# Masking a block of attention scores with one 128-row product in place of two 64-row products

## The chip, the cores and the metric

The kernel runs on 8 cores of one Trainium2 chip. The time is device time of the slowest core, in microseconds. Every core does the same program on its own data: four batches, two halves each (eight heads of the attention, and 512 of the 1024 output rows).

## The reference, cut to what matters

```python
def attn(x, Wq, bq, Wk, bk, Wv, bv, proj):          # x: (4, 1024, 128), 16 heads of 64
    scale = sqrt(64)
    q = einsum('bse,hde->bhsd', x, Wq) + bq
    k = einsum('bse,hde->bhsd', x, Wk) + bk
    v = einsum('bse,hde->bhsd', x, Wv) + bv
    scores = einsum('bhsd,bhtd->bhst', q, k) / scale
    scores = where(triu(ones(s, s), 1), -inf, scores)    # no query sees a later key
    att = softmax(scores) / scale
    z = einsum('bhst,bhtd->bhsd', att, v)
    return z.reshape(b, s, h * dh) @ proj                # the reference's own reshape, without a transpose
x = layernorm(x + attn(x, ...))
x = layernorm(x + moe(x, ...))                           # 16 experts, the best 2, and a shared one
```

## The kernel before

A core has eight heads in four head pairs (NPAIR, n = 0 to 3) and eight query tiles of 128 rows (QT, qt = 0 to 7). A step g is one head pair and query tile, a turn is one head of a step; there are 64 turns. Because of the causal mask, the scores of query tile qt are 128 x (qt + 1)*128 keys.

The main loop on TensorE (from L715) goes over the turns. In each it issues the transposes of the probabilities of four turns ago (L570), the scores of this turn (L561), parts of the weighted values of a step further back (L592), and what shares one bank of PSUM: the projections of the values and of the next head pair, the output projection (L613) and some small products (L643). In some turns ("late", L716) the scores come last. The order is written out by hand in the tables at the top; engines meet through semaphores only. The queue of each engine is in order.

Scores are float32 products in three parts (high by high, high by low, low by high). A head has 64 columns, so a score product contracts 64 rows and uses half of TensorE's 128. In query tiles 0 to 3 (L522) the two heads of a step go to the two halves of the rows, at once; in tile 0 of head pairs 1 to 3 each head goes by itself. In tiles 4 to 7 (L540) each head goes by itself, its keys cut into two parts, one for each half of the rows, from swapped copies of queries and keys.

After the scores comes the mask (L513): a product of an identity and a triangle of -3e38 in bfloat16, which adds the triangle to the last 128 columns of the score tile. It too contracts 64 rows at a time: version 0 of identity and triangle covers one half of the diagonal block, version 1, shifted by 64 rows, the other half. So each head takes two such products, one over 128 columns and one over 64. In the pairs the two heads use different halves of the rows; for a single head both products run on rows 64 to 127. The last of them raises scores_done. VectorE's row maxima wait for it (L930), then ScalarE's exponentials wait for these (L800), and the next scores into the same tile wait for the exponentials (L528, L548). GpSimd normalises the rows (L349), TensorE transposes them (64-row products too, L586), ScalarE and VectorE copy them out of PSUM (L767).

By shape, TensorE has 64 rows x 128 columns for scores, mask and transposes; 128 x 64 for the weighted values (L606); 128 x 128 for the projections, the output projection and nearly all of the experts' work.

GpSimd makes the identities and triangles at the start (L357), before it splits the weights of the values (L390), for which it waits on a DMA. TensorE waits for these constants once, at step 0 (L534).

Of the kernel before, what the change touches and what calls it, by code (L numbers as in the profile page):

```python
# [18 lines left out]
BF16 = mybir.dt.bfloat16  # L19
U32 = mybir.dt.uint32  # L20
ALU = mybir.AluOpType
# [4 lines left out]
P = 128  # L26
BANK = 512
B, S, E = 4, 1024, 128
H, DH = 16, 64
# [89 lines left out]
def at_least(engine, semaphore, value):  # L119

    if value > 0:
        engine.wait_ge(semaphore, value)
# [8 lines left out]
def layer(nc, d, out):  # L131
    with ExitStack() as ctx:
        def sb(name, shape, dt=F32):
            return ctx.enter_context(nc.sbuf_tensor(name, shape, dt))
# [4 lines left out]
        def sem(name):  # L139
            return ctx.enter_context(nc.semaphore(name))  # L140
# [34 lines left out]
        zt = [sb("zt", [P, 2, BANK]), pt[:, :, 0, QT - 2:QT].rearrange("p h k i q -> p h (k i q)")]  # L175
        zs = sb("zs", [P, HP, 2, DH])
        ident = sb("ident", [P, P])
        hide = sb("hide", [P, 2, 2, P], BF16)
        identb, maskb = hide[:, 0, 0], hide[:, 0, 1]


        zeros = sb("zeros", [P, BANK], BF16)
# [46 lines left out]
        zeroed, blank, consts, gs_hi, gs_split = (  # L229
            sem("zeroed"), sem("blank"), sem("consts"), sem("gs_hi"), sem("gs_split"))  # L230
# [6 lines left out]
        scores_done, max_done, exp_done, rinv_done, probs_done = (  # L237
            sem("scores_done"), sem("max_done"), sem("exp_done"), sem("rinv_done"), sem("probs_done"))
# [15 lines left out]
        def keys_below(g):  # L254

            return (g % QT + 1) * DH

        def score_tile(g, h):
            c0 = (g % 2) * BANK if g % QT < HALF else BANK - keys_below(g)
            return ps_s[:, h, c0:c0 + (g % QT + 1) * P]  # L260
# [30 lines left out]
        with nc.Block() as block:  # L291
# [56 lines left out]
            def _(pool):  # L348
# [8 lines left out]
                def constants():  # L357
                    def ones_where_equal(x, base):
                        return nc.gpsimd.affine_select(out=x, in_=x, compare_op=ALU.not_equal, fill=1.0, base=base,
                                                       pattern=[[-1, P]], channel_multiplier=1)  # L360

                    def masked_after(x, base):
                        return nc.gpsimd.affine_select(out=x, in_=x, compare_op=ALU.is_ge, fill=MASKED, base=base,
                                                       pattern=[[-1, P]], channel_multiplier=1)

                    ident2, mask2 = hide[:, 1, 0], hide[:, 1, 1]
                    nc.gpsimd.memset(ident[:, :], 0.0)
                    nc.gpsimd.memset(hide[:, :, :, :], 0.0).then_inc(blank, 1)
                    pool.wait_ge(blank, 1)

                    ones_where_equal(ident[:, :], 0)
                    ones_where_equal(ident2, -DH)
                    masked_after(maskb, 0)
                    masked_after(mask2, -DH).then_inc(blank, 1)
                    pool.wait_ge(blank, 2)

                    ones_where_equal(ident2, DH)
                    nc.gpsimd.affine_select(out=mask2, in_=mask2, compare_op=ALU.is_ge, fill=0.0, base=-DH,
                                            pattern=[[0, P]], channel_multiplier=1).then_inc(blank, 1)
                    nc.gpsimd.tensor_copy(identb, ident[:, :])  # L380
                    pool.wait_ge(blank, 3)
                    masked_after(mask2, DH).then_inc(consts, 1)
                    nc.gpsimd.memset(epst[:, :, :], EPS)
                    nc.gpsimd.memset(mhalf[:, :, :], -0.5)
                    nc.gpsimd.memset(sel[:, :, :].bitcast(F32), 0.0)
                    nc.gpsimd.memset(cT[:, :, :].bitcast(F32), 0.0)
                    nc.gpsimd.iota(iota[:, :, :, :], pattern=[[0, 2 * TT], [1, NE]], base=0, channel_multiplier=0,
                                   allow_small_or_imprecise_dtypes=True).then_inc(consts, 1)
# [49 lines left out]
                def deviation(which, t0, t1, var, done, eps_added, steps):  # L438
# [6 lines left out]
                                            ALU.pow).then_inc(steps, 1)  # L445

                constants()
                split_attention_weights()
                for g in range(STEPS):
# [20 lines left out]
            def _(pe):  # L470
# [39 lines left out]
                    three_products(v_bank(t), [xs[:, i, t * P:(t + 1) * P] for i in range(2)],  # L510
                                   [wv[:, i, :] for i in range(2)]).then_inc(m_filled, 1)

                def hide_future(tile, half, version):  # L513

                    rows = slice(half * DH, (half + 1) * DH)
                    first = 0 if half == version else DH
                    last = nc.tensor.matmul(tile[:, first:P], hide[rows, version, 0, :], hide[rows, version, 1, first:P],  # L517
                                            start=False, stop=version == 1)
                    if version == 1:
                        last.then_inc(scores_done, 1)  # L520

                def scores_of_pair(g, heads=(0, 1)):  # L522

                    n, qt = divmod(g, QT)
                    w = (qt + 1) * P
                    hi, lo = qk[:, n % 2, 0], qk[:, n % 2, 1]
                    rows = [slice(0, DH), slice(DH, P)]
                    at_least(pe, exp_done, 2 * g - 2 if qt > 0 else 2 * g + heads[-1] - 1)  # L528
                    pe.wait_ge(m_freed, M_OF["qk", n, 1] + 1)
                    for i, (x, y) in enumerate(((hi, hi), (hi, lo), (lo, hi))):  # L530
                        for h in heads:
                            nc.tensor.matmul(score_tile(g, h), x[rows[h], 0, qt * P:(qt + 1) * P],  # L532
                                             y[rows[h], 1, 0:w], start=i == 0, stop=False)
                    if g == 0:  # L534
                        pe.wait_ge(consts, 1)
                    for version in range(2):
                        for h in heads:
                            hide_future(score_tile(g, h)[:, w - P:w], h, version)

                def scores_of_head(g, h):  # L540

                    n, qt = divmod(g, QT)
                    w, below = (qt + 1) * P, keys_below(g)
                    rows = [slice(0, DH), slice(DH, P)]
                    keys = [slice(0, below), slice(below, w)]
                    own, other = qk[:, n % 2], kq[:, n % 2]
                    source = [own, other] if h == 0 else [other, own]
                    pe.wait_ge(exp_done, 2 * g + h - 1)  # L548
                    if qt == HALF:
                        pe.wait_ge(m_freed, M_OF["qk", n, 3] + 1)  # L550
                        pe.wait_ge(swapped, 64 * (n + 1))
                    for i, (x, y) in enumerate(((0, 0), (0, 1), (1, 0))):
                        for s in range(2):
                            nc.tensor.matmul(score_tile(g, h)[:, keys[s]],  # L554
                                             source[s][rows[s], x, 0, qt * P:(qt + 1) * P],
                                             source[s][rows[s], y, 1, keys[s]],
                                             start=i == 0, stop=i == 2 and s == 0)
                    for version in range(2):
                        hide_future(score_tile(g, h)[:, w - P:w], 1, version)

                def scores(turn):  # L561
                    g, h = divmod(turn, 2)
                    if g % QT >= HALF:
                        scores_of_head(g, h)
                    elif g > 0 and g % QT == 0:
                        scores_of_pair(g, [h])
                    elif h == 0:
                        scores_of_pair(g)
# [580 lines left out]
def build_program(shapes):  # L1149
    nc = bass.Bass("TRN2", target_bir_lowering=False)  # L1150
    inputs = {name: nc.dram_tensor(name, shape, F32, kind="ExternalInput").ap() for name, shape in shapes.items()}
    out = nc.dram_tensor("out", (T_OUT, E), F32, kind="ExternalOutput").ap()
    layer(nc, inputs, out)
    return nc
# [39 lines left out]
```

## Time and profile before

| what | value |
|---|---|
| median of 3 runs | 181.95 us (180.9 to 182.97) |
| the profiled execution | 181.71 us |
| its span on the slowest core (core 0) | 180.1 us |
| spans of the eight cores | 178.0 to 180.1 us |
| granted TensorE clock, mean of the cores | 0.987 to 0.996 |
| busy TensorE / VectorE / ScalarE / GpSimd | 90% / 67% / 58% / 46% |
| mask products | 128 (64 over 128 columns, 64 over 64 columns) |

The span goes from the first to the last instruction of the slowest core; the execution's time has 1.6 us around it. Starts and lengths in the order of time are in microseconds; the end of a matmul is modelled, its start is not, so distances between starts are the better measure. A line in the order of time can hold several equal instructions (x4): its start is that of the first, its length goes to the end of the last. A window that begins inside such a group shows only the rest of it.

### The profile page before, as it was taken

Reading aid. Unit: us, or ns where it says so; the run is one execution under the profiler, and the core shown is the slowest. Engines: PE = TensorE matmul, PEld = TensorE weight load, DVE = VectorE, ACT = ScalarE, POOL = GpSimd, SP = SyncE. Lnnn points to the kernel's source line nnn. Section 1 sums busy time; section 2 is a strip of 40 time slices with the busy share of each in tenths; the row PEclk is TensorE's granted clock in tenths of the full one; section 3 lists DMA queues with packets and bytes.
Section 4 is the critical chain, followed back from the end, with each engine's and each line's share of the span. In section 5 each row is a group of like instructions: output and inputs, shape, how many; then the busy total and the mean of one; then the engine's idle time right before and its main releaser. Section 6 shows DMA issues by size and latency. Waiting matters only on the chain.

```text
span 180.1 us, 5382 instructions; the slowest of 8 cores (178.0 to 180.1 us)
## 1 busy us (share of the span) xinstructions
PE 162.0 (90%) x1668; PEld 118.9 (66%) x1668; DVE 121.2 (67%) x316; ACT 104.6 (58%) x250; POOL 82.6 (46%) x126
## 2 busy tenths in 40 slices
PE   5679998999999899999989999999999996898790
PEld 2346576667567766765776666678677785797690
DVE  1488978886747688574778858576884615448853
ACT  3543488785758478665846866585698805026200
POOL 7499334443725345422443578979677000100303
PEclk9999999999999999999999999999999998799998
DMA  5849983203608000370720018040000004000000
GB/s 106 232 95 233 275 303 85 71 0 78 159 13 206 21 4 0 63 177 0 172 69 0 4 36 197 5 118 5 0 4 0 4 14 102 2 0 4 18 15 29
DMA packets 15323, 13.13 MB, mean 73 GB/s; under 512 B 9280, under 2 KB 11200, under 8 KB 15296
## 3 DMA queue, kind: packets, MB, share of 16 engines
q1 hardware_dynamic: 13952, 12.27, 27.4%
q10 hardware_dynamic: 1344, 0.53, 1.1%
q8 instruction: 14, 0.23, 0.5%
q14 instruction: 13, 0.11, 0.2%
HBM read 4.14 MB, written 0.26 MB: 24 GB/s over the span
## 4 chain that ended last, share of the span: by engine, by line
PE 76%; issue 6%; DVE 5%; ACT 4%; DMA 3%; POOL 2%; ACTq 1%; SPq 1%; POOLq 0%; DVEq 0%
PE ps_z L606 20%; PE ps_t L586 12%; PE ps_s L554 10%; PE ps_m L474 9%; PE ps_s L532 6%; PE ps_m L618 5%; PE ps_s L474 4%; PE ps_t L707 3%; DMA raw<-w_v 3%; ACT probs L806 2%; PE ps_s L517 2%; PE ps_z L474 1%; DVE negmax L932 1%; DVE qk L916 1%; POOL split L393 1%
## 5 line engine op out<-in xcount | busy, mean ns | idle before, releaser
L354 POOL TENSOR_SCALAR probs<-probs,rinv 128x128 f32<-128x128 f32 (+7 forms) x64 | 47.6, 747 | 53.4 <-DVE rinv L938 53.4
L932 DVE TENSOR_REDUCE negmax<-ps_s 128x1 f32<-128x128 f32 (+7 forms) x64 | 48.2, 753 | 13.0 <-PE ps_s L517 12.8
L806 ACT ACTIVATE probs<-ps_s,negmax 128x128 f32<-128x128 f32 (+7 forms) x64 | 47.7, 745 | 6.0 <-DVE negmax L932 5.1
L606 PE MATMUL ps_z<-pt,v 128*64 128x256 f32 (+1 forms) x320 | 38.4, 368 | 0.5 <-DVE pt L783 0.4
L781 ACT COPY pt<-ps_t 128x384 f32<-128x384 f32 (+5 forms) x48 | 23.0, 479 | 24.7 <-PE ps_t L586 24.5
L783 DVE COPY pt<-ps_t 128x384 f32<-128x384 f32 (+5 forms) x48 | 26.5, 553 | 13.9 <-PE ps_t L586 13.9
L586 PEld LDWEIGHTS ps_t<-ident,probs 64*128 64x128 f32 x576 | 23.6, 139 | 9.4 <-issue 8.1
L586 PE MATMUL ps_t<-ident,probs 64*128 64x64 f32 x576 | 28.9, 229 | 0.1
L554 PE MATMUL ps_s<-kq 64*128 64x320 f32 (+3 forms) x96 | 26.0, 376 | 1.9 <-ACT probs L806 1.8
L606 PEld LDWEIGHTS ps_z<-pt,v 128*64 128x64 f32 x320 | 20.9, 136 | 10.1 <-issue 1.8
L554 PE MATMUL ps_s<-qk 64*128 64x320 f32 (+3 forms) x96 | 26.2, 379 | 0.4 <-ACT probs L806 0.2
L441 POOL TENSOR_TENSOR veps<-mv,epst 128x1 f32<-128x1 f32 x8 | 1.5, 190 | 34.6 <-DVE mv L950 17.5
L554 PEld LDWEIGHTS ps_s<-kq 64*128 64x128 f32 x96 | 15.1, 186 | 3.0 <-issue 2.7
L554 PEld LDWEIGHTS ps_s<-qk 64*128 64x128 f32 x96 | 15.1, 186 | 2.7 <-issue 2.5
L474 PE MATMUL ps_m<-split 128*128 128x512 f32 x48 | 15.3, 427 | 0.9 <-POOL split L395 0.6
L532 PE MATMUL ps_s<-qk 64*128 64x128 f32 (+3 forms) x96 | 13.5, 346 | 0.8 <-DVE qk L916 0.6
L517 PE MATMUL ps_s<-hide 64*128 64x128 bf16 (+1 forms) x128 | 13.4, 208 | 0.0
L938 DVE RECIPROCAL rinv<-rowsum 128x1 f32<-128x1 f32 x64 | 10.0, 156 | 4.4 <-ACT probs L806 3.7
L474 PE MATMUL ps_s<-xn,split 128*128 128x256 f32 x84 | 12.1, 290 | 0.8 <-DVE probs L1034 0.8
L806 ACT ACTIVATION_READ_ACCUMULATOR probs<-ps_s,negmax 128x1 f32 x64 | 12.8, 200 | 0.0
L532 PEld LDWEIGHTS ps_s<-qk 64*128 64x128 f32 x96 | 8.8, 186 | 5.1 <-issue 4.7
L474 PEld LDWEIGHTS ps_s<-xn,split 128*128 128x128 f32 x84 | 10.6, 188 | 1.7 <-issue 1.5
(133 smaller groups left out, 209.3 us busy)
## 6 DMA issues: line engine op xcount, KB each, us to landing
kq<-qk SPq DMA_DIRECT2D x8, 512.0 KB, 6.2
kq<-qk SPq DMA_DIRECT2D x8, 256.0 KB, 3.6
raw<-w_gate_up SPq DMA_DIRECT2D x2, 512.0 KB, 7.3
zs<-zt SPq DMA_DIRECT2D x8, 128.0 KB, 2.4
zs<-pt SPq DMA_DIRECT2D x6, 128.0 KB, 2.4
pw<-proj SPq DMA_DIRECT2D x1, 512.0 KB, 7.7
wd<-w_down SPq DMA_DIRECT2D x1, 512.0 KB, 6.3
raw<-w_qk SPq DMA_DIRECT2D x1, 384.0 KB, 6.6
```

Source lines behind the costliest of these rows:

```text
L354: nc.gpsimd.tensor_scalar(row, row, rinv[:, h, g % RING:g % RING + 1], SCALE, ALU.mult, ALU.mult).then_inc(probs_done, 1)
L474: last = nc.tensor.matmul(bank, a[x], b[y], start=i == 0, stop=i == 2 and not open_end)
L517: last = nc.tensor.matmul(tile[:, first:P], hide[rows, version, 0, :], hide[rows, version, 1, first:P], start=False, stop=version == 1)
L532: nc.tensor.matmul(score_tile(g, h), x[rows[h], 0, qt * P:(qt + 1) * P], y[rows[h], 1, 0:w], start=i == 0, stop=False)
L554: nc.tensor.matmul(score_tile(g, h)[:, keys[s]], source[s][rows[s], x, 0, qt * P:(qt + 1) * P], source[s][rows[s], y, 1, keys[s]], start=i ...
L586: last = nc.tensor.transpose(ps_t[:, half, at:at + DH], probs[rows, head, g % RING, kt * P:(kt + 1) * P], ident[rows, rows])
L606: last = nc.tensor.matmul(ps_z[h * DH:(h + 1) * DH, i0 * P:2 * P], v[:, kt, cols], pt[:, h, gm % 2, kt, i0:2, :].rearrange("p i q -> p (i ...
L781: nc.scalar.copy(dst, src).then_inc(evac_act, 1)
L783: nc.vector.tensor_copy(dst, src).then_inc(evac_dve, 1)
L806: nc.scalar.activation(probs[:, h, g % RING, 0:w], score_tile(g, h), ACT.Exp, bias=negmax[:, h, g % RING:g % RING + 1], accum_out=rowsum[: ...
L932: nc.vector.tensor_reduce(negmax[:, h, g % RING:g % RING + 1], score_tile(g, h), AX.X, ALU.max, negate=True).then_inc(max_done, 1)
L938: nc.vector.reciprocal(rinv[:, h, g % RING:g % RING + 1], rowsum[:, h, g % RING:g % RING + 1]).then_inc(rinv_done, 1)
```

## The change

Identity and triangle become one pair of 128 x 128 bfloat16 tiles. The mask of a head is one product that contracts all 128 rows, over all 128 columns, in place of two products of 64 rows. The shifted identity and triangle, and the instructions of GpSimd that made them, are gone. The order of the work around it stays.

```diff
-        hide = sb("hide", [P, 2, 2, P], BF16)
-        identb, maskb = hide[:, 0, 0], hide[:, 0, 1]
+        hide = sb("hide", [P, 2, P], BF16)
...
-                    ident2, mask2 = hide[:, 1, 0], hide[:, 1, 1]
                     nc.gpsimd.memset(ident[:, :], 0.0)
-                    nc.gpsimd.memset(hide[:, :, :, :], 0.0).then_inc(blank, 1)
+                    nc.gpsimd.memset(hide[:, :, :], 0.0).then_inc(blank, 1)
                     pool.wait_ge(blank, 1)
 
                     ones_where_equal(ident[:, :], 0)
-                    ones_where_equal(ident2, -DH)
-                    masked_after(maskb, 0)
-                    masked_after(mask2, -DH).then_inc(blank, 1)
-                    pool.wait_ge(blank, 2)
-
-                    ones_where_equal(ident2, DH)
-                    nc.gpsimd.affine_select(out=mask2, in_=mask2, compare_op=ALU.is_ge, fill=0.0, base=-DH,
-                                            pattern=[[0, P]], channel_multiplier=1).then_inc(blank, 1)
-                    nc.gpsimd.tensor_copy(identb, ident[:, :])
-                    pool.wait_ge(blank, 3)
-                    masked_after(mask2, DH).then_inc(consts, 1)
+                    ones_where_equal(hide[:, 0], 0)
+                    masked_after(hide[:, 1], 0).then_inc(consts, 1)
...
-                def hide_future(tile, half, version):
-
-                    rows = slice(half * DH, (half + 1) * DH)
-                    first = 0 if half == version else DH
-                    last = nc.tensor.matmul(tile[:, first:P], hide[rows, version, 0, :], hide[rows, version, 1, first:P],
-                                            start=False, stop=version == 1)
-                    if version == 1:
-                        last.then_inc(scores_done, 1)
+                def hide_future(tile):
+
+                    nc.tensor.matmul(tile, hide[:, 0], hide[:, 1], start=False, stop=True).then_inc(scores_done, 1)
...
-                    for version in range(2):
-                        for h in heads:
-                            hide_future(score_tile(g, h)[:, w - P:w], h, version)
+                    for h in heads:
+                        hide_future(score_tile(g, h)[:, w - P:w])
...
-                    for version in range(2):
-                        hide_future(score_tile(g, h)[:, w - P:w], 1, version)
+                    hide_future(score_tile(g, h)[:, w - P:w])
```

## Rows read from the trace of the kernel before

**Rows 1.** The page, busy engines and TensorE's granted clock in 40 slices.

```profile
PE 162.0 (90%) x1668; PEld 118.9 (66%) x1668; DVE 121.2 (67%) x316; ACT 104.6 (58%) x250; POOL 82.6 (46%) x126
...
PEclk9999999999999999999999999999999998799998
```

**Rows 2.** The page, the chain that ended last, shares of the span by engine.

```profile
PE 76%; issue 6%; DVE 5%; ACT 4%; DMA 3%; POOL 2%; ACTq 1%; SPq 1%; POOLq 0%; DVEq 0%
```

**Rows 3.** The waits: who waited for whom, us in total, times, longest.

```profile
DVE negmax L932 <- PE ps_s L517: 12.8, 23, 1.3
...
PE ps_s L554 <- ACT probs L806: 2.0, 7, 0.3
```

**Rows 4.** Order of time on GpSimd: start, length, operation, idle before and releaser.

```profile
3.66 0.28 POOL L380 CAST hide<-ident 128x128 bf16<-128x128 f32 x1
...
8.47 1.73 POOL L393 TENSOR_SCALAR split<-raw 128x512 fp32r<-128x512 f32 x1 [2.70 <-DMA raw<-w_v]
```

**Rows 5.** Order of time on TensorE: projections within and between shapes (rows*columns).

```profile
12.30 0.40 PE L474 MATMUL ps_m<-split 128*128 128x512 f32 x1
12.53 0.86 PE L474 MATMUL ps_z<-split 128*128 128x512 f32 x3
...
17.74 0.96 PE L474 MATMUL ps_z<-split 128*128 128x512 f32 x3
18.54 0.87 PE L474 MATMUL ps_m<-split 128*128 128x512 f32 x3
...
29.76 0.39 PE L474 MATMUL ps_m<-split 128*128 128x512 f32 x1
30.08 0.53 PE L586 MATMUL ps_t<-ident,probs 64*128 64x64 f32 x10
```

**Rows 6.** Order of time on TensorE: tiles 0 (second head) and 1, head pair 1.

```profile
42.60 0.26 PE L517 MATMUL ps_s<-hide 64*128 64x64 bf16 x2
42.66 0.68 PE L586 MATMUL ps_t<-ident,probs 64*128 64x64 f32 x15
43.15 0.36 PE L532 MATMUL ps_s<-qk 64*128 64x256 f32 x1
...
43.59 0.29 PE L517 MATMUL ps_s<-hide 64*128 64x128 bf16 x4
43.81 0.87 PE L606 MATMUL ps_z<-pt,v 128*64 128x256 f32 x8
```

**Rows 7.** Order of time on TensorE: a pair (tile 2), a single head (tile 6).

```profile
46.79 0.26 PE L517 MATMUL ps_s<-hide 64*128 64x128 bf16 x4
46.98 0.44 PE L606 MATMUL ps_z<-pt,v 128*64 128x256 f32 x2
...
31.12 0.26 PE L517 MATMUL ps_s<-hide 64*128 64x64 bf16 x2
31.31 0.44 PE L606 MATMUL ps_z<-pt,v 128*64 128x256 f32 x2
```

**Rows 8.** Order of time on TensorE: tile 4, head pair 1, both heads.

```profile
54.63 0.26 PE L517 MATMUL ps_s<-hide 64*128 64x64 bf16 x2
54.68 0.58 PE L586 MATMUL ps_t<-ident,probs 64*128 64x64 f32 x11
55.21 0.38 PE L554 MATMUL ps_s<-kq 64*128 64x320 f32 x1
...
55.77 0.26 PE L517 MATMUL ps_s<-hide 64*128 64x64 bf16 x2
55.95 0.96 PE L474 MATMUL ps_m<-split 128*128 128x512 f32 x3
```

**Rows 9.** Order of time on VectorE and TensorE: waits in tiles 5 and 7.

```profile
57.99 0.96 DVE L932 TENSOR_REDUCE negmax<-ps_s 128x1 f32<-128x768 f32 x1 [0.85 <-PE ps_s L517]
...
58.73 0.41 PE L554 MATMUL ps_s<-kq 64*128 64x384 f32 x1 [0.35 <-ACT probs L806]
...
68.60 0.46 PE L554 MATMUL ps_s<-kq 64*128 64x512 f32 x1 [0.30 <-ACT probs L806]
```

## The prediction, made before the changed kernel was run

> **What bounds the kernel now.** I read the profile in this order: the busy lines and the clock line of the page, the chain of work that ended last, the list of waits, then the order of time on TensorE around every kind of mask product. TensorE is busy 90% of the span and runs at the full level of 2.4 GHz from the start to near the end [rows 1]; the chain goes through it for 76% of the span [rows 2]. So in the attention part a nanosecond added to TensorE is a nanosecond of the end, unless TensorE stands still shortly after for some other reason. The reader should look for those places. In the middle heads they are few: around the query tiles 4, 5 and 7 TensorE waits some 0.1 to 0.4 us for ScalarE [rows 8, 9], 2.0 us in seven waits over the whole span [rows 3]. VectorE in turn waits for the mask products 23 times, 12.8 us in all [rows 3], because the last of them releases the row maxima; only where nothing else covers it does that reach the end.
>
> **The price of a change of shape.** The 64x128 products (scores, mask, transposes) use half of the array's rows; the projections are 128x128; the weighted values are 128x64. Within one shape, two 512-column products start 0.23 us apart (12.30 and 12.53). From the last projection to a transpose, another shape, it is 0.32 us (29.76 to 30.08): **leaving a shape costs 0.09 us**. Three projections that come after 64-row work need 0.80 us (17.74 to 18.54) where three at the pace of 0.23 need 0.70: **the first full-precision weight load of the new shape costs 0.10 us more** [rows 5]. Between scores, mask and transposes, all 64x128, neither is paid: at 42.60 the mask starts and at 42.66 the transposes are already running [rows 6].
>
> The Trainium skill, "TensorEngine Tiling (Array Packing)", Key Properties, says that changing the tiling mode, as opposed to the tile, drains the engine; "TensorE: Matmul & The Clock Gate", Step-by-step: what each phase is for, gives some 128 cycles for a drain, an estimate of 0.053 us at 2.4 GHz. With that figure for each of the 38 changes of shape that come on top in (a), (b) and (d), the sum below would be about 1.2 us instead of 2.6; the rows have 0.09 and decide.
>
> **The change, part by part.** The 64 score blocks are masked in 51 groups: 13 pairs (both heads at once; four products before, two after) and 38 single heads (two before, one after). Every group follows 64x128 scores, so now each pays 0.09 us ahead of its mask. What follows decides the rest. A mask product of 128 columns is 128/2.4 GHz = 0.053 us, which I take as 0.06; its bf16 load I take as hidden, against at most 0.05 exposed.
>
> (a) Pairs ahead of weighted values, 9 (query tiles 1 to 3 of head pairs 1 to 3). Today from the first mask product to the weighted values 0.22 us (43.59 to 43.81) or 0.19 (46.79 to 46.98) [rows 6, 7], because the two halves of the array work side by side. After: 0.09 + 0.06 + 0.15, the last being the distance from a last mask product to the weighted values (31.12 + 0.26 - 0.22 = 31.16, to 31.31 [rows 7], with 0.22 for a 128-column product). That is 0.30: +0.08 to +0.11 each, up to 0.05 more with the load exposed. Sum 0.95 (0.87 to 1.32).
>
> (b) Singles ahead of weighted values, 11 (tile 6, and the first head of tile 0). Today 0.19 (31.12 to 31.31 [rows 7]), after 0.09 + 0.15 = 0.24: +0.05 each, 0.6 in all (0.45, as tile 0 may come out even, to 1.1 with 0.05 of load exposed).
>
> (c) Groups ahead of 128x128 work, 17. The change of shape was paid behind the mask and is now paid ahead of it, and the projection's load can run while the mask product streams. Today 0.18 (55.77 to 55.95 [rows 8]) + 0.10 entry = 0.28; after 0.09 + 0.06 + 0 to 0.10 = 0.15 to 0.25: a gain of 0.03 to 0.13. It counts in the 6 singles (tile 7 and the last head pair) where TensorE doesn't wait afterwards anyway, at 0.08 each: -0.5 (-0.8 to -0.2). In the others the next scores wait for ScalarE; the four pairs at the start come out near 0.
>
> (d) Groups ahead of transposes, 14 singles. Today the mask runs on one half of the array while the transposes begin on the other. After, the array changes shape twice: 0.09 + 0.06 + 0.09 + 0.05 for the first transposes' load = 0.29, against 0.06 (42.60 to 42.66): **+0.23 each**. In tile 0, second head (3), the next scores follow at 43.15 with no wait [rows 6]: 0.7 (0.6 to 0.85). In tile 4 (4) twelve transposes from 54.63 are through by about 55.05 and the next scores start at 55.21 [rows 8], so 0.14 of the 0.23 could be absorbed; but ScalarE and VectorE wait for the same transposes, so I take 0.7 (0.36 to 0.92). In tile 5 (4) the next scores wait 0.35 us for ScalarE at 58.73 and hide the extra array time; what remains is that VectorE's maximum at 57.99, which has waited 0.85 us for the mask [rows 9], starts later by 0.09 + 0.06 - 0.08 = 0.07, and the next projection's inputs hang on it in three head pairs: 0.2 (0 to 0.4). In tile 7 (3) the wait of 0.30 for ScalarE at 68.60 covers it [rows 9]: 0, and 0.7 if that cover is gone.
>
> (e) GpSimd: four selects and a cast of 0.28 us each (3.66 is the cast; the selects stand around it), half of a memset and two waits of its own fall away. It stands idle for 2.70 us until the DMA of the value weights lands ahead of 8.47 [rows 4]; that transfer hides the edit: 0. If it landed before the constants were done, up to 1.4 us of the start could be gained; the row excludes that. No DMA, no semaphore count and no wait of another engine changes; nobody is queued behind a new wait, as there is none.
>
> **Sum:** 0.95 + 0.6 - 0.5 + 0.7 + 0.7 + 0.2 + 0 + 0 = **+2.6 us** (2.65) on the profiled execution's 181.71 us (span 180.1 and 1.6 around it), so 184.3. The median of the runs is 0.24 above that execution: **184.5 us**. Adding the low ends gives +1.5, the high ends without tile 7's cover +4.4.
>
> **The rivals.**
> Faster: a change of shape costs nothing here, because the drain is time that the mask needs anyway. Then each of the 38 singles drops one 64-column product, worth 0.04 us (of the two that take 0.26 the second, 0.22 long, starts 0.04 after the first [rows 7]), the pairs stay equal, and the six of (c) lose their 0.10 of entry: -1.5 - 0.6 = -2.1 us, 179.8. It decides if the mask product starts less than 0.04 us after its usual place. For it: bf16 products with a short load have no switch in the trace that isn't followed by a full-precision one. Against: mask to weighted values pays 0.15 where the product needs 0.06, and it leaves from bf16 [rows 7]. The Trainium skill, "TensorE: Matmul & The Clock Gate", LDWEIGHTS (loading the stationary operand), says that 32 rows load as slowly as 128, so that a product of half the rows saves nothing; by that alone one for two is a gain. The trace shows the halves working side by side in pairs [rows 6]. Chance 0.06.
>
> Hidden: the added time vanishes in the stalls around tiles 4, 5 and 7 [rows 3, 9]. Of the sum only (a) to (c) remain, and of (a) two thirds, 0.6 + 0.6 - 0.5: +0.7, 182.6. For it: waits of 0.35 and 0.30 close behind two of them [rows 9]. Against: those waits are for work that itself waits for TensorE's earlier scores, so it moves along. Chance 0.17.
>
> Dearer: the later maxima lengthen the loop from scores over VectorE and ScalarE back to the next scores in all single heads; 32 groups in tiles 4 to 7 lose 0.07 more each, 2.2, and tile 7's cover goes: 2.6 + 2.2 + 0.7 = +5.5, 187.4. For it: VectorE waits on masks 23 times [rows 3]. Against: TensorE has other work behind most of them. Chance 0.08.
>
> The forecast keeps 0.69.
>
> **How the numbers follow.** The time is that of the forecast, its own range 183.4 to 186.3. The range reaches to part of the hidden case and of the dearer one: 182.7 to 186.4. About 1% (1.8 us) can be told from no change. Slower by more: the forecast except its lowest end, 0.63, and the dearer case, 0.08: 0.71, with 0.06 of the forecast below the bound of 183.8. Within 1%: 0.06 + 0.17 = 0.23. Faster: 0.06, as 179.8 is 1.2% below 181.95.
>
> **What would show it.** Mask products: 64, 128 rows. From the last score product to the mask some 0.09 us more than now in all groups; ahead of transposes in tile 0 about 0.29 us from end of scores to the first transpose; after a mask the projections' first product no longer 0.10 us longer than the others. TensorE's busy share stays or falls while the span grows. Wrong if masks start right behind the scores, or if the stalls ahead of scores in tiles 4 and 7 shrink by what was added.

## The result, and the profile after

The changed kernel takes 184.94 us (median of 4 runs, 184.49 to 185.13); the kernel before, on the same occasion, 182.46 us. The ratio is 1.0141 (95% interval 1.0091 to 1.0192): slower, near the 184.5 us of the forecast. Ratios, ranges and counts of cores in this document leave out executions in which one die ran over 1% longer at a lower clock, or that were over 1.5% above the fastest of their kernel. The profiled execution took 185.13 us, its slowest core's span is 183.5 us.

The page's busy engines, TensorE's granted clock in 40 slices and the chain that ended last, of the changed kernel:

```profile
PE 167.2 (91%) x1604; PEld 118.2 (64%) x1604; DVE 121.5 (66%) x316; ACT 104.2 (57%) x250; POOL 81.2 (44%) x121
...
PEclk9999999999999999999999999999999998799998
...
PE 77%; ACT 6%; issue 5%; DVE 4%; DMA 4%; ACTq 1%; POOL 1%; SPq 0%; POOLq 0%; DVEq 0%
```

There are 64 products fewer than in [rows 1], and TensorE is busy 5 us longer, 91% of the span in place of 90%. The chain is still TensorE's [rows 2].

The order of time on TensorE in tiles 0 (second head), 1 and 2 of head pair 1, which answers to [rows 6] and the pair of [rows 7]:

```profile
43.33 0.55 PE L516 MATMUL ps_s<-qk 64*128 64x128 f32 x3
43.81 0.23 PE L504 MATMUL ps_s<-hide 128*128 128x128 bf16 x1
43.97 0.71 PE L568 MATMUL ps_t<-ident,probs 64*128 64x64 f32 x16
44.49 0.60 PE L516 MATMUL ps_s<-qk 64*128 64x256 f32 x6
45.03 0.28 PE L504 MATMUL ps_s<-hide 128*128 128x128 bf16 x2
45.24 0.44 PE L588 MATMUL ps_z<-pt,v 128*64 128x256 f32 x2
...
47.59 0.79 PE L516 MATMUL ps_s<-qk 64*128 64x384 f32 x6
48.31 0.29 PE L504 MATMUL ps_s<-hide 128*128 128x128 bf16 x2
48.53 0.44 PE L588 MATMUL ps_z<-pt,v 128*64 128x256 f32 x2
```

The scores that stand ahead of these masks in the kernel before:

```profile
42.21 0.55 PE L532 MATMUL ps_s<-qk 64*128 64x128 f32 x3
...
46.16 0.79 PE L532 MATMUL ps_s<-qk 64*128 64x384 f32 x6
```

The reader sees both changes of shape. In tile 0 the mask starts 0.48 us after the scores' start (0.39 before), and the first transposes 0.16 us after the mask, where they began 0.06 after it in [rows 6]; from there to the next scores it is 0.52 us instead of 0.49. That is 0.09 + 0.10 + 0.03 = 0.22 us. In tile 2 the mask comes 0.72 us after the scores' start (0.63 before) and the weighted values 0.22 us after the mask (0.19 in [rows 7]): 0.12 us.

Tile 6 and the second head of tile 7, which answer to the single of [rows 7] and the projection of [rows 8]:

```profile
67.22 0.23 PE L504 MATMUL ps_s<-hide 128*128 128x128 bf16 x1
67.38 0.44 PE L588 MATMUL ps_z<-pt,v 128*64 128x256 f32 x2
...
71.45 0.23 PE L504 MATMUL ps_s<-hide 128*128 128x128 bf16 x1
71.49 0.94 PE L463 MATMUL ps_m<-split 128*128 128x512 f32 x3
72.36 0.34 PE L568 MATMUL ps_t<-ident,probs 64*128 64x64 f32 x4
```

Out of the mask's shape it takes 0.16 us (67.22 to 67.38), though the weighted values use all 128 rows too; into a projection, the same shape, 0.04 us.

Where the 2.2 us of the attention arose is best read from the starts of the first score products of the stages, as medians of the eight cores (they lie within 0.1 us of each other):

| stretch | before | after | difference |
|---|---|---|---|
| tile 4 of head pair 0 to head pair 1 | 15.56 | 15.73 | +0.17 |
| head pair 1 | 31.91 | 32.70 | +0.79 |
| head pair 2 | 32.05 | 32.83 | +0.78 |
| head pair 3, to the last scores | 30.20 | 30.64 | +0.44 |

The start, up to tile 4, differs from core to core by 1.5 to 1.9 us, in part with the landing of the values' weights (GpSimd begins to split them between 7.4 and 9.4 us), and can't be told apart. The end, from the last scores to the last product, comes in two lengths, in these profiles and in those of the experiments: 40.2 to 40.8 us, and 41.5 to 42.2 us. Two cores before and five after show the long one; the experiments take that up.

### The profile page after: what moved, and what is told of

Read it like the earlier page. It is cut to its first block, busy times and chain, and to the rows that moved or that the text cites. A ratio compares the mean times of both kernels' runs of the same rounds, so it can differ in the third digit from the quotient of the medians.

```text
span 183.5 us, 5244 instructions; the slowest of 8 cores (179.9 to 183.5 us)
## 1 busy us (share of the span) xinstructions
PE 167.2 (91%) x1604; PEld 118.2 (64%) x1604; DVE 121.5 (66%) x316; ACT 104.2 (57%) x250; POOL 81.2 (44%) x121
## 4 chain that ended last, share of the span: by engine, by line
PE 77%; ACT 6%; issue 5%; DVE 4%; DMA 4%; ACTq 1%; POOL 1%; SPq 0%; POOLq 0%; DVEq 0%
PE ps_z L588 20%; PE ps_t L568 12%; PE ps_s L537 9%; PE ps_m L463 7%; PE ps_s L516 6%; PE ps_m L600 5%; PE ps_s L463 4%; PE ps_s L504 4%; ACT probs L788 4%; DMA raw<-xT 4%; PE ps_t L689 3%; PE ps_z L463 2%; DVE qk L898 1%; PE ps_t L479 1%; ACTq L286 1%
## 5 line engine op out<-in xcount | busy, mean ns | idle before, releaser
L568 PE MATMUL ps_t<-ident,probs 64*128 64x64 f32 x576 | 28.2, 231 | 0.1
L568 PEld LDWEIGHTS ps_t<-ident,probs 64*128 64x128 f32 x576 | 21.8, 138 | 9.9 <-issue 8.2
L537 PEld LDWEIGHTS ps_s<-qk 64*128 64x128 f32 x96 | 15.1, 186 | 3.0 <-issue 2.8
L504 PEld LDWEIGHTS ps_s<-hide 128*128 128x128 bf16 x64 | 5.1, 96 | 12.4 <-issue 11.4
L504 PE MATMUL ps_s<-hide 128*128 128x128 bf16 x64 | 12.4, 227 | 0.0
```

Source lines behind the costliest of these rows:

```text
L504: nc.tensor.matmul(tile, hide[:, 0], hide[:, 1], start=False, stop=True).then_inc(scores_done, 1)
L537: nc.tensor.matmul(score_tile(g, h)[:, keys[s]], source[s][rows[s], x, 0, qt * P:(qt + 1) * P], source[s][rows[s], y, 1, keys[s]], start=i ...
L568: last = nc.tensor.transpose(ps_t[:, half, at:at + DH], probs[rows, head, g % RING, kt * P:(kt + 1) * P], ident[rows, rows])
```

## The experiments

**Three parts of the change, each by itself.** Theory: a mask costs the changes of the array's shape around it, so its price depends on what follows. Rival (columns): a product over all rows takes the whole array for its columns, wherever it stands. The identity and the triangle of version 0 are already full 128-row tiles, so a group can be switched over by a condition:

```diff
+                def whole_rows(g, heads):
+                    n, qt = divmod(g, QT)
+                    h = heads[-1]
+                    return (n == 0 and qt < HALF) or (qt in (4, 5, 7) and h == 1) or (n == NPAIR - 1 and qt == 7)
...
+                    if whole_rows(g, heads):
+                        for h in heads:
+                            hide_at_once(score_tile(g, h)[:, w - P:w])
+                        return
...
```

hide_at_once is the product of the changed kernel. The condition above is that of the first part; the others name the groups ahead of transposes and ahead of weighted values.

> The 128-row mask stands only in the 17 groups that are followed by a 128x128 product (the pairs at the start, the second heads of tiles 4, 5 and 7, both heads of tile 7 in the last head pair); the other 34 groups keep the two 64-row products. From the first score product of head pair 1 to that of head pair 2 the kernel before needs 31.90 us and the changed one 32.71. Shape theory (a mask costs what the changes of the array's shape around it cost, so it depends on what follows): the change of shape only moves from behind the mask to ahead of it and the projection's load hides behind the mask: 31.8 in that stretch, about -0.4 us in the whole kernel. Rival, column theory (a product over all 128 rows takes the whole array for its 128 columns, wherever it stands, so the 2.0 us that the attention lost spread evenly over 51 groups, 0.04 each): 32.0 in that stretch (3 groups), +0.7 us in the whole kernel.

Measured: 31.82 us in head pair 1 (31.91 before), 32.01 in 2, 30.02 in 3, together with head pair 0's 15.48 us they are 0.39 us less than before; ratio 0.9983 (0.9949 to 1.0017). TensorE's order of time in tile 7 of this kernel:

```profile
72.23 0.23 PE L520 MATMUL ps_s<-hide 128*128 128x128 bf16 x1
72.27 0.94 PE L474 MATMUL ps_m<-split 128*128 128x512 f32 x3
```

The projection starts 0.04 us after the mask. Same change, opposite sign: the column theory, which has +0.7 us here, falls. The whole time can't tell 0.2% from nothing; the stretches can.

> The 128-row mask stands only in the 14 groups that are followed by transposes (64x128). Shape theory: two changes of shape on top in each; head pair 1 loses 0.25 to 0.33 in tile 0, some 0.06 in each of tiles 4 and 5 and nothing in tile 7, so the stretch from head pair 1 to 2 takes 32.3 us, the whole kernel +1.2 to +1.4 us. Column theory: 4 groups of 0.04 in that stretch, 32.06; +0.55 us in the whole kernel.

Measured: 32.21 us in head pair 1, in all stretches +1.02 us; ratio 1.0060 (1.0028 to 1.0092). TensorE in tile 0:

```profile
43.51 0.23 PE L520 MATMUL ps_s<-hide 128*128 128x128 bf16 x1
43.67 0.71 PE L603 MATMUL ps_t<-ident,probs 64*128 64x64 f32 x16
```

Again 0.16 us from mask to transposes, and +0.19 us from the second head of tile 0 to tile 2, against +0.07 in tile 4, +0.05 in tile 5 and nothing in tile 7. The column theory's 32.06 is off. The shape theory's number was too high by 0.1, and its +1.2 us and more for the whole kernel by some 0.2: it had 0.25 us and more in tile 0, which lost 0.22, and of these tile 1 gave back 0.04.

> The 128-row mask stands only in the 20 groups that are followed by weighted values (128x64). Shape theory: one change of shape on top in each: pairs +0.09 to +0.13, singles +0.06; the stretch from head pair 1 to 2 takes 32.4 us; +1.2 us in the whole kernel. Column theory: 6 groups of 0.04 in that stretch, 32.14; +0.8 us in the whole kernel. By either the three parts add up to the changed kernel's +0.81 in that stretch if they do not hide each other.

Measured: 32.43 us in head pair 1, in all stretches +1.59 us; ratio 1.0127 (1.0051 to 1.0203). In head pair 1: +0.07 in the first head of tile 0, +0.10 over tile 0's second head and tile 1, +0.23 in tiles 2 and 3, +0.13 in tile 6. The shape theory's 32.4 us is met, its +1.2 us for the whole kernel was too low. The three parts give -0.09 + 0.30 + 0.52 = +0.73 in that stretch, the whole change +0.79, so they do not hide each other there. Over all stretches -0.39 + 1.02 + 1.59 = +2.22 us, and the change +2.18.

**The changed kernel again.**

> The changed kernel as it is, on the same chip as the three parts. The stretch from head pair 1 to 2: 32.7 us on all cores. Whole kernel: if the part of the loss that stood behind the last score product (1.25 us as a median of the cores) is due to the change, it shows again on most cores and the ratio is 1.014 or more; if it is the chance of the clock's fall to its lower level after the wait of TensorE near the end, as many cores as in the kernel before show it and the ratio is 1.009 to 1.013.

Measured: 32.69 us in head pair 1; ratio 1.0121 (1.0049 to 1.0194). Two of the eight cores show the long end, as many as before, and the attention's 2.18 of 181.71 us are 1.2%: it is nearly the whole of the change. That the change has no part in the long end is not shown. In the profiles, a core whose clock fell ahead of the kernel's last few us has a mean granted clock of 0.990 or less, every other core 0.993 or more. Over all executions the clock is 0.990 or less on 114 of 520 cores of the kernel before (the three occasions of the experiments) and on 24 of 64 of the changed kernel (both studies), so it fell more often there; why is open. The mean span of a core is 2.4 us longer (181.5 against 179.1 us), of which the stretches account for 2.2.

**One 64-row product per head.** As many mask products as after, in the shape of before. The second product of each head is left out, so half of each diagonal block stays unmasked:

```diff
-                                            start=False, stop=version == 1)
-                    if version == 1:
-                        last.then_inc(scores_done, 1)
+                                            start=False, stop=True)
+                    last.then_inc(scores_done, 1)
...
-                    for version in range(2):
-                        for h in heads:
-                            hide_future(score_tile(g, h)[:, w - P:w], h, version)
+                    for h in heads:
+                        hide_future(score_tile(g, h)[:, w - P:w], h, h)
...
-                    for version in range(2):
-                        hide_future(score_tile(g, h)[:, w - P:w], 1, version)
+                    hide_future(score_tile(g, h)[:, w - P:w], 1, 1)
```

> Each head's mask is one 64-row product over 128 columns, on the half that it uses now (the second product of each head, which covers the other half of the diagonal block, is left out, so half of the block stays unmasked). As many mask products as in the changed kernel, no change of shape. Shape theory: every stretch gets shorter or stays; single heads save the 0.04 us of the left-out 64-column product where TensorE does not wait; the stretch from head pair 1 to 2 goes from 31.90 to 31.6 to 31.8, the whole kernel -0.4 to -1 us. Column theory: the number of products and their 128 columns matter, the shape does not; the stretch is as in the changed kernel but for the pairs, which still work side by side: some 32.2, whole kernel +0.8 us.

Measured: 31.66 us in head pair 1, in all stretches -0.84 us; ratio 0.9964 (0.9931 to 0.9998). TensorE in tiles 0 and 1:

```profile
43.14 0.23 PE L517 MATMUL ps_s<-hide 64*128 64x128 bf16 x1
43.22 0.71 PE L583 MATMUL ps_t<-ident,probs 64*128 64x64 f32 x16
...
44.15 0.26 PE L517 MATMUL ps_s<-hide 64*128 64x128 bf16 x2
44.34 0.44 PE L603 MATMUL ps_z<-pt,v 128*64 128x256 f32 x2
```

Transposes follow the mask after 0.08 us, not 0.16. With the number of products held at the changed kernel's, the shape alone makes 32.70 - 31.66 = 1.04 us in this stretch; in the pairs that includes that the two products, on different halves of the rows here, can no longer work side by side. The dropped product was worth 0.03 us in nearly every step, and nothing in three of them.

**A second 128-row product beside each mask.**

```diff
                 def hide_future(tile):
 
+                    nc.tensor.matmul(tile, hide[:, 0], zeros[:, 0:P], start=False, stop=False)
                     nc.tensor.matmul(tile, hide[:, 0], hide[:, 1], start=False, stop=True).then_inc(scores_done, 1)
```

> The changed kernel with one more 128-row product of 128 columns (identity by zeros) ahead of each mask product, so one product more per head and no change of shape more. Shape theory: the product itself costs its 128 columns, 0.053 to 0.066 us, where TensorE does not wait: against the changed kernel's 32.70 us from head pair 1 to 2 at most 16 x 0.06 = 1.0 us more, and some 0.75 as tiles 4, 5 and 7 hide part: 33.4 to 33.5; per mask that is a third of the 0.15 to 0.23 us that a 128-row mask between 64-row products brought. Column theory (all of a mask's price is its product): the loss of the change is doubled, +0.8 us in that stretch at equal steps in every group, in tile 0 +0.2 us once more.

Measured: 33.41 us in head pair 1, +0.72 against the changed kernel's 32.69; ratio 1.0294 (1.0223 to 1.0365).

```profile
44.46 0.23 PE L504 MATMUL ps_s<-zeros,hide 128*128 128x128 bf16 x1
44.52 0.22 PE L505 MATMUL ps_s<-hide 128*128 128x128 bf16 x1
44.67 0.71 PE L569 MATMUL ps_t<-ident,probs 64*128 64x64 f32 x16
```

By the sum of the stretch both theories are near (33.4 to 33.5 us, and +0.8); tile 0 tells them apart: each of its heads loses 0.06 us, not 0.2. The product itself costs some 0.06 us per mask in every step of head pair 1 but three: the second heads of tiles 4 and 5 and the first of tile 7. In those three steps it adds 0.00. That is a map of where TensorE sets the pace: in 13 of the 16 masks of this head pair, 13 x 0.055 = 0.72.

**The end of the kernel.** TensorE waits 1.6 to 1.8 us for VectorE behind the first step of the experts' down products (four products). The windows of two cores of the changed kernel from 153 to 158 us (busy times, then the granted clock, the DMA share and GB/s), core 1 first, then core 4:

```profile
153.00:158.00 5.00, 4.37 (x26) 4.21 (x24) 1.43 (x6) 0.00 (x0) 0.70 (x2) 0.66 0.01 3
...
153.00:158.00 5.00, 4.01 (x36) 3.85 (x35) 2.50 (x9) 0.00 (x0) 0.76 (x2) 1.00 0.02 5
```

One core has 0.66, a part of the stretch at 1.2 GHz, the other stays at 2.4 GHz. To fill the wait:

```diff
                 for k in range(2):
                     down(0, k)
+                    if k == 0:
+                        for _ in range(7):
+                            nc.tensor.matmul(ps_m[:, :], zeros[:, 0:P], zeros[:, :], start=True, stop=True)
                     expert_weights(0, k + 3)
```

> The kernel before, with seven bfloat16 products of zeros (128x128, 512 columns) put into the 1.7 us in which TensorE waits for VectorE near the end, behind the first two down products; their bank of PSUM is free there. Theory of the clock: in part of the cores of every run the granted clock is at its lower level for a while after that wait, 1.1 to 1.6 us longer from the last scores to the end, and the slowest core nearly always is such a core; with the wait filled all cores show the short end (40.4 us from the last score product to the last product) and the kernel takes 180.6 to 181.2 us, ratio 0.992 to 0.996. Rival: the cores differ for another reason (the transfers that come back at that time): no change, or +0.2 us if the products stand in the way.

> The changed kernel with the same seven products. Theory of the clock: what is left against the kernel before with the products is the attention's loss alone, 0.8 us in head pair 1, 0.8 in 2, 0.4 in 3 and 0.1 to 0.2 in 0: +2.0 to +2.2 us, ratio 1.011 to 1.012 between the two, with a narrower spread than without the products. Rival (part of the change's loss arises behind the last scores): +3 us.

> 128-row masks only in the 17 groups ahead of 128x128 products, and the seven products. If both effects stand, it beats both kernels: 0.3 to 0.4 us below the kernel before with the products, 1 to 1.6 us below the kernel before, ratio 0.990 to 0.995. If the clock's fall has another cause: ratio 0.997 to 0.999, as without the products.

The first of them, the kernel before with the fill, on core 0:

```profile
148.67 1.67 PE L739 MATMUL ps_m<-zeros 128*128 128x512 bf16 x7
150.58 0.36 PE L690 MATMUL ps_s<-cT,sel 128*128 128x256 f32 x1 [0.24 <-DVE raw L1044]
```

The wait is down to 0.24 us. In the profiles of all kernels with the fill, these three and the two below, not one of 40 cores shows the long end; without it 20 of 64 do, and these are the cores whose clock fell right behind the wait. Over all executions with the fill, 35 of 392 cores have a clock of 0.990 or less. So the mechanism holds. The time does not follow as expected: the kernel before with the fill has a ratio of 1.0001 (0.9973 to 1.0030), though its slowest core's span is 179.8 us on average where the kernel before has 180.6. The rest lies outside the span: time less span is 2.2 us in this kernel, in both studies of it, and 1.6 in every other. Why is open. The changed kernel with the fill: 1.0130 (1.0079 to 1.0180), its runs from 183.35 to 185.36 us, no narrower than without, and 1.3% above the kernel before with the fill where 1.1 to 1.2% was expected. Its slowest core, core 2, has a short end, but a fall of the clock near the start; TensorE's order of time and two windows there:

```profile
12.32 1.62 PE L463 MATMUL ps_m<-split 128*128 128x512 f32 x3 [1.74 <-POOL split L384]
...
10.00:15.00 5.00, 3.26 (x14) 2.15 (x12) 2.06 (x6) 0.47 (x3) 4.70 (x4) 0.64 0.81 192
15.00:20.00 5.00, 5.00 (x25) 3.59 (x25) 3.15 (x10) 1.59 (x6) 3.59 (x5) 0.67 1.04 244
```

In three of the five profiles with the fill the slowest core is one whose clock fell near the start. The fill does not reach that place, here a wait of 1.74 us for GpSimd; that may be why the slowest core gains less than the end does. Masks ahead of projections with the fill: 180.89 us, ratio 0.9930 (0.9899 to 0.9961), faster than both kernels.

The first and the last of these once more:

> The kernel before with the seven products in TensorE's wait near the end, once more, on the same chip as the next one, since the first time the spans of the slowest cores were 0.8 us shorter on average and the times 0.3 us. If the fill is worth what the spans say: ratio 0.994 to 0.998.

> 128-row masks only ahead of 128x128 products, and the seven products, once more, beside the kernel before with the products alone. The masks' part is 0.3 to 0.4 us by the stretches between the head pairs, so this should stay 0.002 below the other's ratio, at 0.991 to 0.996; if it comes out equal to it or above, the gain of the masks does not reach the end.

Measured: the kernel before with the fill 0.9996 (0.9960 to 1.0031), no change again, against the expectation; masks ahead of projections with the fill 180.88 us, 0.9934 (0.9898 to 0.9970). The version is faster twice, by 0.7%. How that splits is less sure: by the slowest core's span the fill brings 0.7 to 0.8 us and the masks 0.5 us more; by the times the fill alone brings nothing.

## Why the prediction was right, point by point, and where it missed

| step | predicted | measured |
|---|---|---|
| (a) with tile 0's part of (d): pairs ahead of values, and tile 0, second head | 0.95 + 0.7 | +1.53 |
| (b) singles ahead of weighted values | 0.6 | +0.61 |
| (c) ahead of 128x128 work | -0.5 | -0.37 |
| (d) tile 4 | 0.7 | +0.25 |
| (d) tile 5 | 0.2 | +0.18 |
| (d) tile 7 | 0 | 0.00 |
| sum in the attention | +2.6 | +2.2 |

Measured are differences between the starts of score groups, medians of the cores; tile 0 and tile 1 are taken together as one step's gain is the next one's loss. In (c) five of the six groups are measured; the sixth stands behind the last scores.

**The price of a change of shape** was right: 0.09 us out of the scores in every group shown, and 0.16 from the mask to another shape where the rows gave 0.15. The entry of 0.10 us for a projection's load became 0.07 behind a mask: three projections take 0.87 us from 71.49 to the transposes, where they took 0.90 in the same place before, and would take 0.80 without any entry.

```profile
69.59 0.97 PE L474 MATMUL ps_m<-split 128*128 128x512 f32 x3
70.49 0.28 PE L586 MATMUL ps_t<-ident,probs 64*128 64x64 f32 x2
```

These two lines are of the kernel before. The estimate by the page "TensorE: Matmul & The Clock Gate" of the Trainium skill, Step-by-step, with a drain of 128 cycles, would have made 1.2 us of the sum; the starts of the masks, 0.09 us later in every group shown, decide for the row's 0.09. That changing the tiling mode drains the engine, as the Trainium skill's "TensorEngine Tiling (Array Packing)", Key Properties, has it, agrees with these 0.09 us.

**Pairs (a)** cost 0.09 to 0.13 us where TensorE sets the pace, at the high side of the row's estimate. But not all nine were on the path: in tile 2 of head pair 3 the step even got 0.04 us shorter. Part (a) counted all nine.

**Tile 4 in (d)** is the term that was sized wrong, 0.7 for 0.25. I let the transposes' delay through because ScalarE waits for them. It does, 0.53 us where it was 0.30, but the next exponential does not hang on it. TensorE, VectorE and ScalarE in the changed kernel:

```profile
55.78 0.38 PE L537 MATMUL ps_s<-qk 64*128 64x320 f32 x1
...
56.41 0.23 PE L504 MATMUL ps_s<-hide 128*128 128x128 bf16 x1
...
56.75 0.83 DVE L914 TENSOR_REDUCE negmax<-ps_s 128x1 f32<-128x640 f32 x1
...
57.31 0.48 ACT L763 COPY pt<-ps_t 128x384 f32<-128x384 f32 x1 [0.53 <-PE ps_t L568]
57.72 0.80 ACT L788 ACTIVATE probs<-ps_s,negmax 128x640 f32<-128x640 f32 x1
```

TensorE's scores and VectorE's maximum in the kernel before, whose mask stands in [rows 8]:

```profile
54.08 0.41 PE L554 MATMUL ps_s<-qk 64*128 64x320 f32 x1
...
54.99 0.82 DVE L932 TENSOR_REDUCE negmax<-ps_s 128x1 f32<-128x640 f32 x1
```

ScalarE's copy waits 0.53 us for the transposes; yet the exponential starts 0.14 us after VectorE's maximum ends (57.58), and it is the maximum that sets it. The maximum follows the mask: it starts 0.11 us after the mask's end (56.64), as it started 0.10 us after it before (54.89). The later mask moves it from 0.91 us behind the scores' start to 0.97 us, and these 0.06 us are what each of the four steps lost, 0.25 in all, less than my low end of 0.36. So the path in tile 4 is that of tile 5, from the mask over the maximum, and not that over the transposes.

**Tile 7 in (d)** cost nothing, as expected, but not by the wait of 0.30 us that I named: that wait did not shrink. The changed kernel:

```profile
69.45 0.23 PE L504 MATMUL ps_s<-hide 128*128 128x128 bf16 x1
69.65 0.59 PE L568 MATMUL ps_t<-ident,probs 64*128 64x64 f32 x12
...
70.54 0.46 PE L537 MATMUL ps_s<-kq 64*128 64x512 f32 x1 [0.30 <-ACT probs L788]
```

The kernel before:

```profile
67.42 0.26 PE L517 MATMUL ps_s<-hide 64*128 64x64 bf16 x2
67.71 0.59 PE L586 MATMUL ps_t<-ident,probs 64*128 64x64 f32 x12
```

The transposes follow the mask after 0.29 us before, not after 0.06 as in tile 0, and after 0.20 us now: the mask comes later and they don't. What holds them the trace does not name. The term's size was right by luck.

**The maxima** started later in tile 5 as expected; VectorE's order of time:

```profile
59.81 0.96 DVE L914 TENSOR_REDUCE negmax<-ps_s 128x1 f32<-128x768 f32 x1 [0.91 <-PE ps_s L504]
```

And the list of waits, us in total, times, longest:

```profile
DVE negmax L914 <- PE ps_s L504: 14.4, 24, 1.4
```

The wait is 0.91 us, 0.06 more than in [rows 9], and the step lost 0.06. Over all, VectorE waits 1.6 us longer than in [rows 3]; the dearer rival, which let all of that through, did not come.

**GpSimd** was right: its order of time shows it waiting longer than in [rows 4], and for the same DMA.

```profile
9.44 1.50 POOL L382 TENSOR_SCALAR split<-raw 128x512 fp32r<-128x512 f32 x1 [5.34 <-DMA raw<-w_v]
```

**The rivals.** "Faster" (no price for the shape) fell with the starts of the masks. "Hidden" was wrong in size, but hiding took more than I allowed, some 0.4 us of the forecast's 2.6. That the median came so near to 184.5 is in part luck: the sum was too large by 0.4 us, and the median of the kernel before came out 0.5 us above the 181.95 that it was added to. The fair comparison is the ratio: 1.2 to 1.4% measured, 1.4% forecast.

**The signs.** Two of those named did not come: TensorE's busy share did not stay or fall, it rose from 90% to 91%, and the projections behind a mask still had 0.07 us of entry.

## What to carry to other kernels

A product that has to stand between products of another tile shape pays for leaving theirs and coming back, 0.22 us here for one of 0.06; two half-size products in the shape of the neighbours are cheaper than one full one. The same product is a gain where what follows has its shape. So read the shapes of the neighbours in TensorE's order of time before merging small products, and count a delay only at steps where TensorE sets the pace; doubling the product shows which these are.

## What the runs showed of the hardware that was not expected

A wait of TensorE of 1.6 to 1.8 us between fairly busy stretches was followed on 20 of 64 cores by a stretch at the lower clock that made the end 1.1 to 1.8 us longer; seven products of zeros in the wait kept the clock up there on 40 of 40. A wait of 1.74 us near the start came with such a fall, too, on one core of the changed kernel with the fill (granted clock 0.64 and 0.67). And the kernel before with the fill had 0.6 us more outside its span than all others, twice, with nothing in the trace that shows why.
